# VectorE inverts the sums before the cast and adds the heads before the subtraction in slots 3 and 5 of an attention kernel

## The chip, the cores and the metric

The kernel runs on one core of a Trainium2 chip. The metric is the device time of one execution in microseconds (us), the median of several runs. Traces come from one further execution with the hardware profiler on. TensorE multiplies matrices (PE in the rows, PEld is its weight load), VectorE is DVE, ScalarE is ACT, GpSimd is POOL, and SP only starts transfers.

## What is computed

Two stages on x of 4 batches x 1024 tokens x 128 channels, all in float32. Only the first stage meets the change:

```python
x = L0_attn_x
x = x + _layernorm(_L0_attn_ref(_layernorm(x), L0_attn_weight))
x = x + _layernorm(_L0_ffn_ref(_layernorm(x), ...))      # a mixing layer, then 8 experts, the best 2 per token

def _L0_attn_ref(x, weight):                             # 16 heads of 8 channels
    y = x.reshape(b, t, 16, 8).transpose(0, 2, 1, 3)
    scores = einsum('bhtk,bhsk->bhts', y, y) / sqrt(8)
    attn = softmax(scores, axis=-1)
    o = einsum('bhts,bsc->bhtc', attn, x)                # every head weights the full 128 channels
    return o.transpose(0, 2, 1, 3).reshape(b, t, 16 * 128) @ weight
```

## The kernel before

The attention is worked in 32 pairs of heads, 8 for each batch. A loop iteration `it` (0 to 15) holds two pairs, `par` 0 and 1. A pair has 8 slots, numbered `k` 0 to 7 (`slot` 0 to 15 over both pairs). Slots 0 to 3 serve the first half of the 1024 query tokens, slots 4 to 7 the second. Each engine runs its own program in order, and semaphores tie them together. The loop bodies are written for iteration 0, then a loop for 1 to 3, then 4, 5 and 6 written out, then a loop from 7 on (`each_iteration`).

What one slot does:

- TensorE: `scores` (L615) puts four 128 x 512 score tiles into `ps_s`. It runs three slots ahead (`AHEAD = 3`) and waits for `exp_done`, the exponential of the slot before, because `ps_s` is one buffer. Then `weighted` (L653, L660) multiplies the exponentials by the values: 8 matmuls with `e_hi`, 4 with `e_lo`, into `ps_acc[half]`. The products need a high and a low part, which is why the exponential is split.
- ScalarE: the exponential (L923) of `ps_s` into `e_full`, which has two buffers, so that the one for slot g waits until slot g-2 has been subtracted (`split_done`). Then the copy of three quarters of it into `e_hi` (L929, semaphore `hi_act`). It also moves each finished half of `ps_acc` into `ctx_t` (L885).
- VectorE: the cast of the last quarter into `e_hi` (L1174, `hi_dve`), then the subtraction `e_lo = e_full - e_hi` (L1184, `split_done`). `e_hi` and `e_lo` have four buffers each (`RING = 4`).

Each pair's result is projected one pair later. TensorE's `project` (L675) runs behind `weighted` of slots 0 and 2, once for each half of the tokens, and puts its 16 matmuls into `ps_acc[1]`. VectorE's `add_heads` follows in slots 3 and 5. It waits for `proj_ready`, takes the reciprocal of the softmax sums (L1069, `z_ready`), and adds both heads into `acc` with eight instructions (L1076, `head_added`). `ps_acc[1]` is also where `weighted` of slots 4 to 7 accumulates, so slot 4 may not start before the second half has been added:

```python
if i == 0 and half == 1:
    need(pe, head_added, 4 * (2 * it + par))
```

From iteration 4 on VectorE also carries the layer norms and the mixing layer of finished rows, in small pieces behind the slots (`row_waits`, `row_work`): from iteration 6 on an addition in slot 3 (L1148) and statistics in slot 4 (L1086), for whose result slot 5 waits (`gate_step`). GpSimd turns variances into reciprocal roots (`row_root`, L534 and L536) when VectorE has put them together (L1091).

Of the kernel before, what the change touches and what calls it, by code (L numbers as in the profile page):

```python
# [21 lines left out]
ITERS = NPAIR // 2  # L22
# [26 lines left out]
AHEAD = 3  # L49
# [24 lines left out]
def need(eng, sem, value):  # L74

    if isinstance(value, int) and value <= 0:
        return
    eng.wait_ge(sem, value)

def build(nc, x, w_attn, attn_wt, gate_wt, gu_w, down_w, ln_cols, out):
# [4 lines left out]
    with ctx:  # L86
# [6 lines left out]
        def ps(name, shape):  # L93
            return ctx.enter_context(nc.psum_tensor(name, shape, F32))
# [122 lines left out]
        ps_s = ps("ps_s", [P, 4, HALF])  # L217
        ps_acc = [ps("ps_acc0", [P, 2, HALF]), ps("ps_acc1", [P, 2, HALF])]
# [95 lines left out]
        def blk(t, n):  # L314

            return t[:, bass.ds(n, 1), :].rearrange("p a c -> p (a c)")
# [14 lines left out]
        def staging_free(eng, k):  # L331

            if k in (RING - 2, RING - 1):
                eng.wait_ge(parts_stored[k - RING + 3], NVAL)

        def item(it, low, lag):

            return it - lag if low >= lag else None

        def item_rows(t, m):
            return t[:, bass.ds(m * RB, RB), :]
# [666 lines left out]
        def _(dve):  # L1009
            steps = [0]  # L1010

            def done(ins):

                steps[0] += 1
                ins.then_inc(dve_step, 1)
                dve.wait_ge(dve_step, steps[0])

            def moments(src, n):

                for i in range(n.start, n.stop):  # L1020
                    ins = dve.bn_stats(stats[:, i, :], src[:, i, :])  # L1021
                done(ins)
                for i in range(n.start, n.stop):
                    ins = dve.bn_aggr(mv[:, i, :], stats[:, i, :])
                ins.then_inc(var_ready, 1)
# [35 lines left out]
                    x_moments(3)  # L1061
            low_transposes(NB - 1)

            def add_heads(it, par, half, ps=ps_acc[1][:]):
                p = 2 * it + par
                blocks = slice(half * 4, half * 4 + 4)
                need(dve, proj_ready, 2 * p + half + 1)
                need(dve, head_added, 4 * p + 2 * half - 2)
                dve.reciprocal(z_inv[:, :, blocks], ps.rearrange("p h (n c) -> p h n c", c=C)[:, :, :, ONES]).then_inc(z_ready, 1)  # L1069
                need(dve, z_ready, 2 * p + half + 1)  # L1070
                for head in range(2):

                    need(dve, head_added, 4 * p + 2 * half + head)
                    for n in range(4):
                        rows_sum = blk(acc, (it // IPB) * TB + half * 4 + n)
                        ins = dve.scalar_tensor_tensor(rows_sum, ps[:, head, n * P:(n + 1) * P],  # L1076
                                                       z_inv[:, head, half * 4 + n:half * 4 + n + 1], rows_sum,
                                                       ALU.mult, ALU.add)
                    ins.then_inc(head_added, 1)

            def last_channel(rows):
                return dve.tensor_reduce(rows[:, :, ONES:C], rows[:, :, 0:ONES], AXX, ALU.add, negate=True)
# [17 lines left out]
            def row_waits(it, low, slot):  # L1100

                if (m := item(it, low, 4)) is not None:
                    if slot == 6:

                        need(dve, head_added, 8 * it)
                    for at, steps_before in ((7, 2), (11, 5), (12, 6), (15, 8)):
                        if slot == at:
                            need(dve, res_step, N_RES * m + steps_before)
                if (m := item(it, low, 5)) is not None and slot == 0:
                    need(dve, res_step, N_RES * m + 9)  # L1110
                if (m := item(it, low, 6)) is not None and slot in (4, 5):
                    need(dve, gate_step, N_GATE * m + slot - 3)
# [46 lines left out]
            def iteration(it, low):  # L1159
                for slot in range(2 * GROUPS):  # L1160
                    par, k = slot // GROUPS, slot % GROUPS
                    prev = (it, 0) if par else (it - 1, 1)
                    g = 16 * it + slot
                    full, hi, lo = e_full[:, k % 2], e_hi[k % RING], e_lo[k % RING]
                    if low == 0:
                        staging_free(dve, slot)
                    if low == 0 and slot == GROUPS + AHEAD:

                        dve.wait_ge(const_ready, CONSTS)
                    row_waits(it, low, slot)  # L1170
                    need(dve, exp_done, g + 1)

                    need(dve, pv_done, g - RING + 1)
                    dve.tensor_copy(hi[:, ACT_UNITS:, :], full[:, ACT_UNITS:, :]).then_inc(hi_dve, 1)  # L1174
                    if low == 0 and slot == 4:
                        dve.wait_ge(w_less_last, 1)
                        dve.tensor_reduce(w_mean[:], w_all[:], AXX, ALU.add).then_inc(w_summed, 1)
                    if slot == 6 and (m := item(it, low, 4)) is not None:
                        last_channel(item_rows(acc, m)).then_inc(res_step, 1)
                    need(dve, hi_dve, g + 1)  # L1180
                    need(dve, hi_act, g + 1)
                    if slot == 6 and (m := item(it, low, 4)) is not None:
                        need(dve, res_step, N_RES * m + 1)
                    dve.tensor_tensor(lo[:], full, hi[:], ALU.subtract).then_inc(split_done, 1)  # L1184
                    if not (low == 0 and par == 0):
                        if k in (AHEAD, AHEAD + 2):
                            add_heads(*prev, (k - AHEAD) // 2)
                    row_work(it, low, slot)

            each_iteration(dve, iteration)  # L1190

            halves_last = (slice(LAST, MID), slice(MID, NT))
# [6 lines left out]
                return zn[:, i - TAIL_GATE, :]  # L1199

            for half, n in enumerate(halves_last):
                add_heads(ITERS - 1, 1, half, ps_s[:, 2 * half:2 * half + 2, :])
                dve.wait_ge(head_added, 4 * NPAIR - 2 + 2 * half)
                done(last_channel(acc[:, n, :]))
                moments(acc, n)
# [92 lines left out]
            for c in range(NCHUNK):  # L1298
                k, n = c * CHUNK // NT, slice(c * CHUNK % NT, c * CHUNK % NT + CHUNK)
# [98 lines left out]
```

## Time and profile before

| | |
|---|---|
| median of 3 runs | 1412.1 us (1411.98 to 1414.36) |
| the profiled execution | 1411.98 us, of which the span is 1410.1 us |
| TensorE matmul busy | 1245.3 us, 88% of the span |
| VectorE busy | 1112.8 us, 79% |
| ScalarE busy | 1105.1 us, 78% |
| GpSimd busy | 306.7 us, 22% |
| mean granted TensorE clock | 0.953 of full speed |

Busy shares are means over unlike stages. The attention takes the first 1060 us or so, and the experts' part the rest. Matmuls are pipelined, so a busy TensorE is not one at its peak. What tells of a stage is which engine waits in it, and for whom.

### The profile page before, as it was taken

Reading aid. Unit: us, or ns where it says so; the run is one execution under the profiler, and the core shown is the slowest. Engines: PE = TensorE matmul, PEld = TensorE weight load, DVE = VectorE, ACT = ScalarE, POOL = GpSimd, SP = SyncE. Lnnn points to the kernel's source line nnn. Section 1 sums busy time; section 2 is a strip of 40 time slices with the busy share of each in tenths; the row PEclk is TensorE's granted clock in tenths of the full one; section 3 lists DMA queues with packets and bytes.
Section 4 is the critical chain, followed back from the end, with each engine's and each line's share of the span. In section 5 each row is a group of like instructions: output and inputs, shape, how many; then the busy total and the mean of one; then the engine's idle time right before and its main releaser. Section 6 shows DMA issues by size and latency. Waiting matters only on the chain.

```text
span 1410.1 us, 22214 instructions
## 1 busy us (share of the span) xinstructions
PE 1245.3 (88%) x6759; PEld 953.6 (68%) x6760; DVE 1112.8 (79%) x2023; ACT 1105.1 (78%) x1004; POOL 306.7 (22%) x321
## 2 busy tenths in 40 slices
PE   2899999999999999999999999999994329999970
PEld 1577777777777776777777777777673328888860
DVE  6888888888889888988888888888897883343438
ACT  5998989999989889889898989888980226666645
POOL 6400000001010110101010101011012455666644
PEclk9999999999999999999999999999997559999995
DMA  7511112332111222222212322111204001111125
GB/s 176 155 31 31 30 30 33 71 73 33 30 31 30 35 60 65 36 42 36 41 33 32 88 33 33 30 33 30 34 4 179 23 6 42 46 46 47 47 60 154
DMA packets 45887, 72.92 MB, mean 52 GB/s; under 512 B 11696, under 2 KB 32304, under 8 KB 45328
## 3 DMA queue, kind: packets, MB, share of 16 engines
q1 hardware_dynamic: 41296, 63.02, 21.5%
q0 software_dynamic: 4544, 9.32, 2.3%
q8 instruction: 24, 0.39, 0.1%
q14 instruction: 23, 0.19, 0.0%
HBM read 25.70 MB, written 11.99 MB: 27 GB/s over the span
## 4 chain that ended last, share of the span: by engine, by line
PE 65%; DVE 15%; issue 10%; ACT 7%; POOL 1%; DVEq 1%; DMA 0%; SPq 0%; ACTq 0%
PE ps_acc L653 26%; PE ps_acc L660 12%; PE ps_s L834 7%; PE ps_s L615 5%; DVE acc L1076 5%; PE ps_acc L822 4%; PE ps_acc L675 4%; ACT e_full L923 4%; ACT e_hi L929 2%; PE ps_acc L815 2%; DVE e_hi L1174 1%; DVE acc L1031 1%; DVE tile_hot L1304 1%; DVE stats L1021 1%; DVE z_t L1302 1%
## 5 line engine op out<-in xcount | busy, mean ns | idle before, releaser
L1184 DVE TENSOR_TENSOR e_lo<-e_full,e_hi 128x2048 fp32r<-128x2048 f32 x256 | 586.9, 2292 | 99.1 <-ACT e_hi L929 94.0
L923 ACT ACTIVATE e_full<-ps_s 128x2048 f32<-128x2048 f32 x256 | 481.3, 1880 | 96.7 <-PE ps_s L615 92.9
L653 PE MATMUL ps_acc<-e_hi,val_hi 128*128 128x512 f32 x1024 | 431.1, 421 | 23.4 <-DVE acc L1076 23.2
L653 PE MATMUL ps_acc<-e_hi,val_lo 128*128 128x512 f32 x1024 | 404.9, 395 | 0.0
L929 ACT ACTIVATE e_hi<-e_full 128x1536 fp32r<-128x1536 f32 x256 | 380.9, 1488 | 10.1
L660 PE MATMUL ps_acc<-e_lo,val_hi 128*128 128x512 f32 x1024 | 278.1, 393 | 0.0
L653 PEld LDWEIGHTS ps_acc<-e_hi,val_hi 128*128 128x128 f32 x1024 | 192.8, 188 | 116.3 <-issue 46.3
L660 PEld LDWEIGHTS ps_acc<-e_lo,val_hi 128*128 128x128 f32 x1024 | 192.4, 188 | 45.4
L653 PEld LDWEIGHTS ps_acc<-e_hi,val_lo 128*128 128x128 f32 x1024 | 193.6, 189 | 34.6
L1076 DVE SCALAR_TENSOR_TENSOR acc<-ps_acc,z_inv,acc 128x128 f32 (+1 forms) x496 | 139.7, 344 | 11.9 <-DVE z_inv L1069 8.3
L615 PE MATMUL ps_s<-stack_r,stack_l 32*128 32x512 f32 x1024 | 130.9, 499 | 10.6 <-ACT e_full L923 8.2
L1174 DVE CAST e_hi<-e_full 128x512 fp32r<-128x512 f32 x256 | 112.7, 440 | 22.2 <-ACT e_full L923 8.4
L534 POOL TENSOR_TENSOR var_res<-mv_res,eps_rows 128x2 f32<-128x2 f32 x24 | 6.0, 250 | 557.6 <-DVE mv_res L1091 557.6
L675 PEld LDWEIGHTS ps_acc<-w_all,ctx_t 128*128 128x128 f32 x992 | 120.3, 191 | 5.1
L675 PE MATMUL ps_acc<-w_all,ctx_t 128*128 (+1 forms) x992 | 120.6, 275 | 0.0
L1346 DVE TENSOR_TENSOR rows_lo<-zn,rows_hi 128x128 fp32r<-128x128 f32 x71 | 20.8, 293 | 117.7 <-ACT rows_hi L985 117.7
L615 PEld LDWEIGHTS ps_s<-stack_r,stack_l 32*128 32x128 f32 x1024 | 49.4, 183 | 88.9 <-issue 66.2
L985 ACT ACTIVATE zn<-ps_acc,ln_sb 128x128 f32<-128x128 f32 x71 | 32.5, 457 | 80.6 <-PE ps_acc L842 80.6
L575 POOL DMA_INDIRECT back_dram<-zn,row_of x71 | 70.0, 986 | 48.4 <-DVE zn L1351 44.0
L822 PE MATMUL ps_acc<-down_sb,gu_raw 128*128 x568 | 75.1, 275 | 0.0
L571 POOL DMA_INDIRECT zn<-zn_dram,token_of x71 | 68.9, 970 | 28.0 <-PE ps_acc L842 20.9
L885 ACT ACTIVATE ctx_t<-ps_acc 128x1024 f32<-128x1024 f32 x64 | 64.5, 1007 | 10.5 <-PE ps_acc L660 10.5
(190 smaller groups left out, 1190.4 us busy)
## 6 DMA issues: line engine op xcount, KB each, us to landing
stack_l<-xt SPq DMA_DIRECT2D x256, 64.0 KB, 2.4
stack_r<-xt SPq DMA_DIRECT2D x256, 64.0 KB, 2.5
gu_raw<-gu_w SPq DMA_DIRECT2D x1, 4096.0 KB, 12.8
val_hi<-xn_dram SPq DMA_DIRECT2D x6, 512.0 KB, 3.4
val_lo<-xn_dram SPq DMA_DIRECT2D x6, 512.0 KB, 4.4
x_sb<-x SPq DMA_DIRECT2D x4, 512.0 KB, 5.8
xn_dram<-e_hi SPq DMA_DIRECT2D x4, 512.0 KB, 4.6
down_sb<-down_w SPq DMA_DIRECT2D x1, 2048.0 KB, 17.3
```

Source lines behind the costliest of these rows:

```text
L575: pool.indirect_dma_start(back_dram[:], bass.IndirectOffsetOnAxis(row_of[:, n:n + 1], 0), y_sb[n % UNROLL], None).then_inc(y_stored[n % UN ...
L615: last = pe.matmul(ps_s[:, u, :], stack_l[par][32 * u:32 * u + 32, s * P:(s + 1) * P], stack_r[par][32 * u:32 * u + 32, half * HALF:(half ...
L653: pe.matmul(ps_acc[half][:, head, :], v[par][:, s, :], e_hi[k % RING][:, u, :], start=(i == 0 and head not in begun), stop=False)
L660: last = pe.matmul(ps_acc[half][:, head, :], val_hi[par][:, s, :], e_lo[k % RING][:, u, :], start=False, stop=(i == 3 and u >= 2))
L675: last = pe.matmul(ps_acc[1][:, head, n * P:(n + 1) * P], ctx_t[:, head, half, n * P:(n + 1) * P], head_weights(it, par, head), start=True ...
L822: last = pe.matmul(ps_y[s % 2], inner_t[s % 2][:, n * P:(n + 1) * P], down_sb[:, bass.ds(down_e, 1), n, :].rearrange("p a c -> p (a c)"), ...
L834: last = pe.matmul(ps_gu[s % 2][:, part, :], row[s], w[:, bass.ds(gu_e, 1), cols].rearrange("p a f -> p (a f)"), start=(n == 0), stop=(n = ...
L923: act.activation(e_full[:, k % 2], ps_s[:], ACT.Exp, scale=SCALE).then_inc(exp_done, 1)
L929: act.activation(e_hi[k % RING][:, 0:ACT_UNITS, :], e_full[:, k % 2, 0:ACT_UNITS, :], ACT.Copy).then_inc(hi_act, 1)
L1076: ins = dve.scalar_tensor_tensor(rows_sum, ps[:, head, n * P:(n + 1) * P], z_inv[:, head, half * 4 + n:half * 4 + n + 1], rows_sum, ALU.mu ...
L1174: dve.tensor_copy(hi[:, ACT_UNITS:, :], full[:, ACT_UNITS:, :]).then_inc(hi_dve, 1)
L1184: dve.tensor_tensor(lo[:], full, hi[:], ALU.subtract).then_inc(split_done, 1)
```

## The change

In slots 3 and 5 `add_heads` is cut in two. `invert_sums`, with the wait for the projection and the reciprocal, now comes ahead of the slot's cast. The eight additions come behind the cast and ahead of the subtraction. Nothing else is moved, and no instruction is added or removed. Behind the loops, in the tail, both parts still run one after the other.

```diff
-            def add_heads(it, par, half, ps=ps_acc[1][:]):
+            def invert_sums(it, par, half, ps=ps_acc[1][:]):
                 p = 2 * it + par
                 blocks = slice(half * 4, half * 4 + 4)
                 need(dve, proj_ready, 2 * p + half + 1)
                 need(dve, head_added, 4 * p + 2 * half - 2)
                 dve.reciprocal(z_inv[:, :, blocks], ps.rearrange("p h (n c) -> p h n c", c=C)[:, :, :, ONES]).then_inc(z_ready, 1)
+
+            def add_heads(it, par, half, ps=ps_acc[1][:]):
+                p = 2 * it + par
                 need(dve, z_ready, 2 * p + half + 1)
                 for head in range(2):
...
                     row_waits(it, low, slot)
+                    adding = k in (AHEAD, AHEAD + 2) and not (low == 0 and par == 0)
+                    if adding:
+                        invert_sums(*prev, (k - AHEAD) // 2)
                     need(dve, exp_done, g + 1)
 
                     need(dve, pv_done, g - RING + 1)
...
+                    if adding:
+                        add_heads(*prev, (k - AHEAD) // 2)
...
                     dve.tensor_tensor(lo[:], full, hi[:], ALU.subtract).then_inc(split_done, 1)
-                    if not (low == 0 and par == 0):
-                        if k in (AHEAD, AHEAD + 2):
-                            add_heads(*prev, (k - AHEAD) // 2)
                     row_work(it, low, slot)
```

VectorE, slot 3 of the first pair in the loop over iterations 1 to 3, before the change (L78 is the helper that waits, its instructions are the sequencer's):

```order
L1174 CAST e_hi<-e_full 128x512 [waits pv_done,exp_done]
L1184 TENSOR_TENSOR e_lo<-e_full,e_hi 128x2048 [waits hi_act,hi_dve]
L78 ISA
L78 ISA [waits proj_ready]
L1069 RECIPROCAL z_inv<-ps_acc 128x2x4 [waits head_added]
L1076 SCALAR_TENSOR_TENSOR acc<-ps_acc,z_inv,acc 128x128 [waits head_added,z_ready]
L1076 SCALAR_TENSOR_TENSOR acc<-ps_acc,z_inv,acc 128x128 x3
```

The same place after the change:

```order
L78 ISA
L78 ISA [waits proj_ready]
L1069 RECIPROCAL z_inv<-ps_acc 128x2x4 [waits head_added]
L78 REGISTER_ALU
L1180 CAST e_hi<-e_full 128x512 [waits pv_done,exp_done]
L1079 SCALAR_TENSOR_TENSOR acc<-ps_acc,z_inv,acc 128x128 [waits head_added,z_ready]
L1079 SCALAR_TENSOR_TENSOR acc<-ps_acc,z_inv,acc 128x128 x3
L78 REGISTER_ALU
L1079 SCALAR_TENSOR_TENSOR acc<-ps_acc,z_inv,acc 128x128 [waits head_added]
L1079 SCALAR_TENSOR_TENSOR acc<-ps_acc,z_inv,acc 128x128 x3
L1192 TENSOR_TENSOR e_lo<-e_full,e_hi 128x2048 [waits hi_act,hi_dve]
```

The wait for the projection now stands in front of the cast, and the subtraction behind all eight additions.

VectorE, slot 5 of the first pair in the loop from iteration 7 on, after the change, from the wait for the statistics of slot 4 to the first addition:

```order
L78 REGISTER_ALU
L78 REGISTER_ALU [waits gate_step]
L1069 RECIPROCAL z_inv<-ps_acc 128x2x4 [waits head_added,proj_ready]
L78 REGISTER_ALU
L1180 CAST e_hi<-e_full 128x512 [waits pv_done,exp_done]
L78 REGISTER_ALU [waits z_ready]
L1079 ISA [waits head_added]
L1079 SCALAR_TENSOR_TENSOR acc<-ps_acc,z_inv,acc 128x128
```

In this slot the reciprocal also comes to stand behind the wait for `gate_step`; before, only the cast stood there.

## Rows read from the trace of the kernel before

**Rows 1.** Busy time in two stretches; PE, PEld, DVE, ACT, POOL, then clock, DMA.

```profile
100.00:500.00 400.00, 395.27 (x2052) 292.35 (x2053) 344.84 (x510) 362.27 (x236) 17.34 (x22) 1.00 0.22 38
500.00:1060.00 560.00, 541.74 (x2841) 402.37 (x2840) 493.16 (x812) 496.36 (x341) 55.15 (x68) 1.00 0.22 39
```

**Rows 2.** Who waited for whom: us in total, times, longest us.

```profile
DVE e_lo L1184 <- ACT e_hi L929: 94.0, 119, 1.2
ACT e_full L923 <- PE ps_s L615: 92.9, 77, 2.3
...
PE ps_acc L653 <- DVE acc L1076: 23.2, 24, 1.4
```

**Rows 3.** Timeline, TensorE and ScalarE, first pair of iteration 8: start, duration.

```profile
548.19 1.95 PE L675 MATMUL ps_acc<-w_all,ctx_t 128*128 x16
...
556.82 1.95 PE L675 MATMUL ps_acc<-w_all,ctx_t 128*128 x16
...
562.12 0.51 PE L615 MATMUL ps_s<-stack_r,stack_l 32*128 32x512 f32 x4
...
563.46 1.87 ACT L923 ACTIVATE e_full<-ps_s 128x2048 f32<-128x2048 f32 x1
...
563.95 0.50 PE L653 MATMUL ps_acc<-e_hi,val_hi 128*128 128x512 f32 x1 [1.32 <-DVE acc L1076]
...
566.93 0.51 PE L615 MATMUL ps_s<-stack_r,stack_l 32*128 32x512 f32 x4
```

**Rows 4.** Timeline, TensorE, second pair of iteration 8.

```profile
581.11 1.95 PE L675 MATMUL ps_acc<-w_all,ctx_t 128*128 x16
...
595.04 0.51 PE L615 MATMUL ps_s<-stack_r,stack_l 32*128 32x512 f32 x4
...
596.39 0.51 PE L653 MATMUL ps_acc<-e_hi,val_hi 128*128 128x512 f32 x1 [0.83 <-DVE acc L1076]
```

**Rows 5.** Timeline, VectorE, slots 3 to 5 of the pair of rows 3.

```profile
552.35 2.29 DVE L1076 SCALAR_TENSOR_TENSOR acc<-ps_acc,z_inv,acc 128x128 f32 x8 [0.22 <-DVE z_inv L1069]
554.55 0.42 DVE L1148 TENSOR_TENSOR acc<-acc,mix_sb 128x256 f32 x1
555.16 0.43 DVE L1174 CAST e_hi<-e_full 128x512 fp32r<-128x512 f32 x1 [0.19 <-DVE acc L1148]
555.62 2.29 DVE L1184 TENSOR_TENSOR e_lo<-e_full,e_hi 128x2048 fp32r<-128x2048 f32 x1
557.83 0.48 DVE L1086 BATCH_NORM_STATS2 stats_gate<-acc 128x6 f32 x2
558.50 0.43 DVE L1174 CAST e_hi<-e_full 128x512 fp32r<-128x512 f32 x1 [0.19 <-DVE stats_gate L1086]
```

**Rows 6.** Timeline, handovers from engine to engine where the later one waited.

```profile
59.95 2.29 DVE L1184 TENSOR_TENSOR e_lo<-e_full,e_hi 128x2048 fp32r<-128x2048 f32 x1
...
62.27 1.88 ACT L923 ACTIVATE e_full<-ps_s 128x2048 f32<-128x2048 f32 x1 [1.07 <-DVE e_lo L1184]
...
64.20 0.50 PE L615 MATMUL ps_s<-stack_r,stack_l 32*128 32x512 f32 x4 [0.91 <-ACT e_full L923]
...
1063.61 1.95 PE L691 MATMUL ps_s<-w_all,ctx_t 128*128 128x128 f32 x16
...
1065.60 0.21 DVE L1069 RECIPROCAL z_inv<-ps_s 128x8 f32<-128x8 f32 x1 [4.66 <-PE ps_s L691]
1065.84 2.29 DVE L1076 SCALAR_TENSOR_TENSOR acc<-ps_s,z_inv,acc 128x128 f32<-128x128 f32 x8
```

**Rows 7.** Timeline, GpSimd beside a cast, and two of GpSimd's powers.

```profile
53.96 5.67 POOL L493 TENSOR_TENSOR w_all<-w_all,w_mean 128x2048 f32<-128x2048 f32 x1
...
56.07 3.84 DVE L1174 CAST e_hi<-e_full 128x512 fp32r<-128x512 f32 x1
...
505.59 1.01 POOL L536 TENSOR_TENSOR rstd_res<-var_res,minus_half 128x2 f32<-128x2 f32 x1
...
526.07 2.75 POOL L536 TENSOR_TENSOR rstd_res<-var_res,minus_half 128x2 f32<-128x2 f32 x1
```

More of the change, by code:

```diff
@@ L1201, in _ @@
             for half, n in enumerate(halves_last):
+                invert_sums(ITERS - 1, 1, half, ps_s[:, 2 * half:2 * half + 2, :])
                 add_heads(ITERS - 1, 1, half, ps_s[:, 2 * half:2 * half + 2, :])
```

## The prediction

> **What bounds the kernel now.** I read the busy times by stretch first, then the waits, then the timeline of two pairs of heads. In the attention TensorE is the bound: it is busy for 395.3 of 400 us in the stretch without row work in most of its pairs, and for 541.7 of 560 us where VectorE also carries the layer norms, at a granted clock of 1.00 in both [rows 1]. What can be won is what TensorE waits. The list of waits has one of weight: 24 times, 23.2 us in all, the first `weighted` of slot 4 waits for the last addition of heads [rows 2]. The other two waits there are long but belong to engines that are not the bound: VectorE waits 94.0 us for the copy on ScalarE, and ScalarE 92.9 us for the scores. They are slack, and they tell how far either can be made later without harm.
>
> The timeline shows where the 23.2 us lie. In the first pair of iteration 8 TensorE is through with the scores of slot 7 at 562.12 + 0.51 = 562.63 and gets to `weighted` of slot 4 at 563.95: 1.32 us lost [rows 3]. In the second pair it loses 0.83 us [rows 4]. So a full iteration with row work loses 2.15 us.
>
> **What the change moves.** VectorE's instructions stay the same ones. In slots 3 and 5 the additions come a subtraction earlier, and the subtraction comes later by the additions. The subtraction has two readers. One is the `e_lo` part of `weighted` three slots on, which has time. The other is ScalarE: the exponential two slots on overwrites the buffer that is being subtracted, so slot 7's exponential waits for slot 5's subtraction. And TensorE waits for that exponential before the scores of the next pair's slot 0, which it issues right behind `weighted` of slot 4. So a wait on the additions can turn into one on the exponential, one slot later. The whole question is how much of the 23.2 us comes back there.
>
> I walk that chain with durations taken start to start. Projection to reciprocal is 1.99 us (1063.61 to 1065.60), the reciprocal 0.24 (1065.60 to 1065.84), subtraction to the exponential that waits for it 2.32 (59.95 to 62.27), that exponential to the scores 1.93 (62.27 to 64.20) [rows 6]. Eight additions take 2.20, a cast 0.46, a subtraction 2.21 until the next instruction, the addition of the mixing layer with the wait for its own result 0.61, the statistics with theirs 0.67 [rows 5].
>
> *An ordinary pair.* From the start of the second projection: 1.99 + 0.24 + 0.46 + 2.20 + 2.32 + 1.93 = 9.14 us until the next pair's scores can start. TensorE's own way there is 562.12 - 556.82 = 5.30 for projection and slot 3's work, 0.51 for the scores, and 566.93 - 563.95 = 2.98 for `weighted`: 8.79 us [rows 3]. It waits 0.35 us, in every pair, also in those that wait for nothing now.
>
> *The first pair of an iteration with row work* (slot 3 adds the mixing layer, slot 5 waits for statistics). First projection at 548.19, reciprocal at 550.18, cast, additions, subtraction at 553.08, mixing layer 555.29, cast of slot 4 at 555.90, subtraction 556.36, statistics 558.57, reciprocal of slot 5 at 559.24. The projection was ready at 556.82 + 1.99 = 558.81, so here VectorE is late, by 0.43. Additions end at about 562.2, before TensorE asks at 562.63: the wait of 1.32 is gone. The subtraction starts at 562.14, the exponential at 564.46 instead of 563.46 [rows 3], the scores at 566.39 instead of 566.93. Of 1.32 us 0.54 are won, and TensorE waits 0.78 in the new place.
>
> *The second pair.* All is 0.54 earlier: projections at 580.57 and 589.20 (581.11 [rows 4] and the 8.63 between the two of rows 3). Reciprocal at 582.56, subtraction 585.46, statistics 587.67, cast 588.34, subtraction 588.80, end 591.01, and two small aggregations, for which I take 0.2: 591.2. The second projection is ready at 591.19, a tie. Then 7.15 us to the scores, 598.35 instead of 596.39 + 2.98 = 599.37. Of 0.83 us 0.48 are won and 0.35 stay.
>
> What is moved past the head of a slot is covered: slot 3's cast and its copy are needed by TensorE three slots later, and slot 5's exponential, which becomes 553.08 + 2.32 = 555.40, ends at 557.3, while the scores of slot 6 that wait for it stand behind the second projection of 556.82, that is after 558.7. Without that cover each 0.1 us there would be 3 us in all (30 pairs).
>
 The nearest rows are the pauses of 0.19 behind an instruction whose result the next waits for, and of 0.22 between reciprocal and additions [rows 5]. The low bound is nothing, since a cast of 0.46 now lies between reciprocal and additions and covers the second kind. The high bound is 0.44 a pair (a pause at both adds). I take 0.15, for slot 3 alone, the first kind less the handover already in the 1.99. It counts in the 17 pairs from iteration 7 to the first of 15; in iterations 1 to 3 slot 4 has slack for it.
>
> **The sum.** New waits: 11 ordinary pairs up to iteration 5 at 0.35 = 3.9; iteration 6, written out, 0.78 + 0.35 = 1.1; eight iterations (7 to 14) at 0.93 + 0.50 = 11.4; the first pair of 15, 0.93. The last pair has no scores behind it. Together 17.3 us in place of 23.2: 5.9 us won. The profiled execution took 1411.98 us, 0.1 below the median of 1412.1, so I forecast 1406 us. Without any pause 2.5 us more are won (1403.5), with 0.44 a pair 4.9 less (1411).
>
> **Rivals.**
>
> *All of it is won.* If the exponential of slot 7 is not what the scores end up waiting for, 23.2 us go: 1389 us. ScalarE's 92.9 us of slack speak for it. Against it: the slack lies before slots 4 to 6, and slot 7's exponential now starts at 563.46 with its scores ready since 562.63. It has to wait for the subtraction, and I see no way round the sum of 9.14.
>
> *Evenly exchanged.* The pauses of the sequencer stay at 0.22 in both slots, 0.44 a pair: 1411 us, no difference. For it: the pause of 0.22 is there in the rows. Against: it came behind a wait for the reciprocal, and a cast now runs meanwhile.
>
> *Slower: GpSimd gets in ahead of the cast.* In slot 12 VectorE hands a variance to GpSimd, whose power takes 1.01 us, or 2.75 when it is held up [rows 7]. Now the next cast follows at once. After the change a wait for the projection stands between, so the power may start first, and a cast can be held by GpSimd: one took 3.84 instead of 0.43 us and ended just behind a GpSimd instruction that ran from 53.96 for 5.67 us [rows 7]. That cast is in the chain, in the second pair of 12 iterations (4 to 15): up to 1.01 us each, 11 counting those with scores behind them, 11 us, 1417 us. It decides from 0.54 us an iteration on. Against it: in my walk VectorE reaches slot 5 in a tie with the projection, so the cast comes 0.24 later than now at best, and the power is the second of two GpSimd instructions.
>
> The Trainium skill (SBUF — State Buffer, Who interferes with whom) says that VectorE and GpSimd share one port pair as an exclusive lock: a cast in a two-port mode and a GpSimd instruction block each other whole, whichever issues first. The cast of 3.84 us agrees with it. By that rule the sum stays 1406 us if the cast comes first and becomes 1417 us if the power does.
>
> That the change does not do what it says is excluded by the order of VectorE's instructions.
>
> **Chances and numbers.** My forecast (waits of 15 to 20 us in the new place): 0.55. All won: 0.06. Even: 0.21. Slower: 0.18. About 0.2%, 2.8 us, is what a measurement of this kernel can tell from no change. The forecast's own range is 1403 to 1410 us and a sliver of it falls within 2.8 us; faster 0.60, same 0.23, slower 0.17. For eight times in ten I leave out the case of all won and the far end of the slower one: 1400 to 1416 us.
>
> **What the changed profile would show.** Right: the wait of `weighted` on the additions nearly gone; in its place scores (L615) waiting for the exponential about 30 times, 0.3 to 1.0 us each, 15 to 20 us in all; ScalarE's exponentials of slots 5 and 7 waiting for the subtraction; VectorE waiting for the projection ahead of the reciprocal. The walk is wrong if the scores wait less than 10 us in all, or if slot 5's reciprocal in first pairs starts at the projection's end rather than behind the statistics. The forecast fails upward if casts in slot 13 last about 1 us, or if TensorE waits more than 1.1 us a pair.

## The result, and the profile after

The changed kernel takes 1399.15 us (median of 5 runs, 1398.69 to 1399.71). The kernel before, timed beside it, takes 1412.8 us (5 runs, 1411.98 to 1414.36). The ratio is 0.990, with a 95% interval of 0.989 to 0.992. So 13.65 us are won where 6 were forecast, and the time lies just below the range of 1400 to 1416 us.

The list of waits of the changed kernel, in the columns of [rows 2]:

```profile
ACT e_full L923 <- DVE e_lo L1192: 54.6, 58, 1.7
...
DVE z_inv L1069 <- PE ps_acc L675: 52.3, 40, 2.2
...
DVE e_lo L1192 <- ACT e_hi L929: 47.7, 71, 1.1
...
ACT e_full L923 <- PE ps_s L615: 31.8, 62, 2.3
...
PE ps_s L615 <- ACT e_full L923: 17.7, 33, 2.5
```

The same list of the kernel before has this row on the scores:

```profile
PE ps_s L615 <- ACT e_full L923: 8.2, 5, 2.5
```

The wait of `weighted` on the additions, 23.2 us in [rows 2], has no row any more. In its place the scores wait for the exponential 28 times more than before, 17.7 - 8.2 = 9.5 us. The balance is 23.2 - 9.5 = 13.7 us, and 13.65 were measured. That they meet to a few hundredths is luck: the two profiled executions themselves differ by 12.2 us (spans of 1410.1 and 1397.9), and the list leaves out waits of 0.15 us and less, of which the changed kernel has two new ones. To within some 1.5 us, the gain is TensorE's waits. The slack of the other two engines went into the new chain: ScalarE, which waited 92.9 us for scores, now waits 31.8 us for them and 54.6 us for the subtraction. VectorE's 94.0 us of waiting for the copy are 47.7, and it waits 52.3 us for the projection.

Busy time of the changed kernel in the two stretches of [rows 1]:

```profile
100.00:500.00 400.00, 397.14 (x2062) 293.60 (x2058) 341.74 (x511) 363.17 (x235) 15.01 (x22) 1.00 0.22 39
500.00:1060.00 560.00, 550.92 (x2896) 410.32 (x2896) 495.31 (x837) 495.95 (x345) 36.47 (x70) 1.00 0.22 39
```

TensorE's busy time rises from 395.3 to 397.1 us in the first, and from 541.7 to 550.9 us in the second. Where the row work lies, most is won.

Iteration 8 of the changed kernel, TensorE (start, duration, operation, and the wait before it), to be read beside [rows 3, 4]:

```profile
546.43 1.95 PE L675 MATMUL ps_acc<-w_all,ctx_t 128*128 x16
...
555.07 1.95 PE L675 MATMUL ps_acc<-w_all,ctx_t 128*128 x16
...
560.37 0.51 PE L615 MATMUL ps_s<-stack_r,stack_l 32*128 32x512 f32 x4
...
564.42 0.51 PE L615 MATMUL ps_s<-stack_r,stack_l 32*128 32x512 f32 x4 [0.55 <-ACT e_full L923]
...
587.24 1.95 PE L675 MATMUL ps_acc<-w_all,ctx_t 128*128 x16
...
596.29 0.51 PE L615 MATMUL ps_s<-stack_r,stack_l 32*128 32x512 f32 x4 [0.25 <-ACT e_full L923]
```

The waits of 1.32 and 0.83 us on the additions have become 0.55 and 0.25 us on the exponential, one slot later, where the prediction looked for them. It had priced them at 0.93 and 0.50.

VectorE in the first pair of that iteration, slots 3 and 5:

```profile
548.52 0.21 DVE L1069 RECIPROCAL z_inv<-ps_acc 128x8 f32<-128x8 f32 x1 [1.21 <-PE ps_acc L675]
548.69 0.43 DVE L1180 CAST e_hi<-e_full 128x512 fp32r<-128x512 f32 x1
549.03 2.28 DVE L1079 SCALAR_TENSOR_TENSOR acc<-ps_acc,z_inv,acc 128x128 f32 x8
...
557.38 0.21 DVE L1069 RECIPROCAL z_inv<-ps_acc 128x8 f32<-128x8 f32 x1 [0.19 <-DVE stats_gate L1089]
557.55 0.43 DVE L1180 CAST e_hi<-e_full 128x512 fp32r<-128x512 f32 x1
557.89 2.28 DVE L1079 SCALAR_TENSOR_TENSOR acc<-ps_acc,z_inv,acc 128x128 f32 x8
560.09 2.28 DVE L1192 TENSOR_TENSOR e_lo<-e_full,e_hi 128x2048 fp32r<-128x2048 f32 x1
```

The order is as walked: in slot 5 the reciprocal starts behind the statistics of slot 4, not at the end of the projection. But from start to start the reciprocal takes 0.17 us and the cast 0.34, where the walk had 0.24 and 0.46 [rows 5, 6].

An ordinary pair of the changed kernel, from the second projection to the scores that wait:

```profile
364.65 1.95 PE L675 MATMUL ps_acc<-w_all,ctx_t 128*128 128x128 f32 x16
...
366.63 0.21 DVE L1069 RECIPROCAL z_inv<-ps_acc 128x8 f32<-128x8 f32 x1 [1.07 <-PE ps_acc L675]
366.76 0.38 DVE L1180 CAST e_hi<-e_full 128x512 fp32r<-128x512 f32 x1
...
367.06 2.28 DVE L1079 SCALAR_TENSOR_TENSOR acc<-ps_acc,z_inv,acc 128x128 f32<-128x128 f32 x8
...
369.25 2.28 DVE L1192 TENSOR_TENSOR e_lo<-e_full,e_hi 128x2048 fp32r<-128x2048 f32 x1
...
371.57 1.89 ACT L923 ACTIVATE e_full<-ps_s 128x2048 f32<-128x2048 f32 x1
...
373.60 0.50 PE L615 MATMUL ps_s<-stack_r,stack_l 32*128 32x512 f32 x4 [0.15 <-ACT e_full L923]
```

This is the chain whose links the prediction added up to 9.14 us: 1.98 + 0.13 + 0.30 + 2.19 + 2.32 + 2.03 = 8.95 us. TensorE's own way is 8.95 - 0.15 = 8.80 us, forecast 8.79. In place of 0.35 us it waits 0.15 here, and 0.15 to 0.25 in all eleven ordinary pairs. Two of them, of 0.15 us, are those that the list leaves out, so the new waits are 9.8 us in 30 pairs.

### The profile page after: what moved, and what is told of

It reads as the page before. It is cut to its first block, busy times and chain, and to the rows that moved or that the text cites. A ratio compares the mean times of both kernels' runs of the same rounds, so it can differ in the third digit from the quotient of the medians.

```text
span 1397.9 us, 22215 instructions
## 1 busy us (share of the span) xinstructions
PE 1246.5 (89%) x6759; PEld 954.4 (68%) x6760; DVE 1104.8 (79%) x2023; ACT 1103.2 (79%) x1004; POOL 284.8 (20%) x321
## 4 chain that ended last, share of the span: by engine, by line
PE 61%; DVE 22%; ACT 7%; issue 6%; DVEq 1%; POOL 1%; DMA 0%; ACTq 0%; SPq 0%
PE ps_acc L653 23%; PE ps_acc L660 10%; DVE e_lo L1192 8%; PE ps_s L834 7%; DVE acc L1079 6%; PE ps_acc L675 6%; ACT e_full L923 6%; PE ps_s L615 5%; PE ps_acc L822 4%; PE ps_acc L815 2%; DVE e_hi L1180 1%; DVE acc L1031 1%; DVE tile_hot L1310 1%; DVE stats L1021 1%; DVE z_t L1308 1%
## 5 line engine op out<-in xcount | busy, mean ns | idle before, releaser
L1192 DVE TENSOR_TENSOR e_lo<-e_full,e_hi 128x2048 fp32r<-128x2048 f32 x256 | 586.2, 2290 | 52.8 <-ACT e_hi L929 47.7
L923 ACT ACTIVATE e_full<-ps_s 128x2048 f32<-128x2048 f32 x256 | 480.7, 1878 | 87.4 <-DVE e_lo L1192 54.6
L615 PE MATMUL ps_s<-stack_r,stack_l 32*128 32x512 f32 x1024 | 130.9, 499 | 20.4 <-ACT e_full L923 17.7
```

The lines of the kernel that those rows point to most:

```text
L615: last = pe.matmul(ps_s[:, u, :], stack_l[par][32 * u:32 * u + 32, s * P:(s + 1) * P], stack_r[par][32 * u:32 * u + 32, half * HALF:(half ...
L923: act.activation(e_full[:, k % 2], ps_s[:], ACT.Exp, scale=SCALE).then_inc(exp_done, 1)
```

## The experiments

Two theories stood against each other after the result. **The waits for the own result:** the two prices in the walk were read from rows in which the later instruction waits for a semaphore that the earlier one sets. In the changed order reciprocal and cast have no such wait between them, so both are cheaper. **The cover:** the walk's prices hold, and something that it did not see, such as slot 3's order or slack of ScalarE, hides the rest. In the diffs - is the changed kernel and + the experiment. All were timed beside the kernel before, which took 1412.93 us (9 runs) for the first four and 1412.76 us (9 runs) for the last four.

**The waits put back.** VectorE's order stays. The cast waits for the reciprocal, the first addition for the cast.

```diff
                     if adding:
                         invert_sums(*prev, (k - AHEAD) // 2)
+                        need(dve, z_ready, 2 * (2 * prev[0] + prev[1]) + (k - AHEAD) // 2 + 1)
...
                     if adding:
+                        need(dve, hi_dve, g + 1)
                         add_heads(*prev, (k - AHEAD) // 2)
```

> The changed kernel with two waits of VectorE on its own results put back, the order unchanged: the cast of slots 3 and 5 waits until the reciprocal is written, and the first addition until the cast is. Theory: the walk of the prediction was right and its prices of 0.24 us (reciprocal to next) and 0.46 us (cast to next) held a wait for the own result that the new order no longer has (0.17 and 0.35 in the changed trace). Then the two gaps come back to about 0.24 and 0.46 or more, the scores behind slot 4 of the pair before wait 0.3 to 0.4 us in ordinary pairs and about 0.8 or 0.9 in first pairs with row work, 15 to 19 us in all instead of about 10, and the time is 1404 to 1408 us. Rival: the gain above the forecast came from elsewhere (GpSimd's shorter powers, TensorE's own stream). Then the time stays within 1.5 us of the changed kernel's 1399.2 us.

Measured: 1421.33 us (1421.15 to 1421.64), ratio to before 1.006 (1.0047 to 1.0075). VectorE, in an iteration that is written out and in a loop with a run-time index:

```profile
370.51 0.21 DVE L1069 RECIPROCAL z_inv<-ps_acc 128x8 f32<-128x8 f32 x1 [0.77 <-PE ps_acc L675]
370.75 0.43 DVE L1181 CAST e_hi<-e_full 128x512 fp32r<-128x512 f32 x1
371.21 2.29 DVE L1079 SCALAR_TENSOR_TENSOR acc<-ps_acc,z_inv,acc 128x128 f32<-128x128 f32 x8
...
631.03 0.21 DVE L1069 RECIPROCAL z_inv<-ps_acc 128x8 f32<-128x8 f32 x1 [0.19 <-DVE stats_gate L1089]
631.43 0.43 DVE L1181 CAST e_hi<-e_full 128x512 fp32r<-128x512 f32 x1 [0.19 <-DVE z_inv L1069]
632.10 2.29 DVE L1079 SCALAR_TENSOR_TENSOR acc<-ps_acc,z_inv,acc 128x128 f32 x8 [0.24 <-DVE e_hi L1181]
```

In the written-out iteration the two gaps are 0.24 and 0.46 us again, to the hundredth what the prediction used, in place of 0.13 and 0.30. Ordinary pairs of the written-out iterations now wait 0.43 to 0.46 us, where the links above with these two prices give 1.98 + 0.24 + 0.46 + 2.19 + 2.32 + 2.03 - 8.80 = 0.42. That is the theory, shown link by link. GpSimd's powers of slot 12 stay short here (0.89 to 0.92 us), so they did not carry the gain. The size was missed: in the loops the gaps become 0.40 and 0.67 us, with 0.19 and 0.24 of idle time in front, so a slot there costs 0.56 us more than the change and not 0.19. From iteration 7 on the scores wait 1.12 to 1.15 us in nearly every pair, and `weighted` another 0.44 to 0.48 us in first pairs. The list of waits:

```profile
PE ps_s L615 <- ACT e_full L923: 34.8, 35, 2.5
...
PE ps_acc L653 <- DVE acc L1079: 4.1, 9, 0.5
```

Two waits that hold up nothing but VectorE's next instruction cost 22 us and turn the gain into a loss of 8. That the sequencer's work on the run-time value makes the difference between 0.24 and 0.40 is likely, but not shown: no run separates it.

**Slot 5 alone.** Slot 3 gets the order of before.

```diff
-                    if adding:
+                    if adding and k != AHEAD:
                         invert_sums(*prev, (k - AHEAD) // 2)
...
-                    if adding:
+                    if adding and k != AHEAD:
                         add_heads(*prev, (k - AHEAD) // 2)
...
                     dve.tensor_tensor(lo[:], full, hi[:], ALU.subtract).then_inc(split_done, 1)
+                    if adding and k == AHEAD:
+                        invert_sums(*prev, (k - AHEAD) // 2)
+                        add_heads(*prev, (k - AHEAD) // 2)
```

> Slot 5 in the new order, slot 3 in the old one. Theory: what frees TensorE is slot 5 alone, since slot 4 of the matmuls waits for slot 5's additions; slot 3's new order only makes VectorE wait for the first projection ahead of its cast and so brings it late to slot 5 in first pairs with row work. With slot 3 as before, VectorE reaches slot 5 there before the second projection is ready (558.50 against 558.81 in the frame of rows 3), the wait of the scores falls from 0.56 to about 0.2 us, others stay at 0.22 to 0.25: 3 to 4 us faster than the changed kernel, 1395 to 1397 us. Rival: the earlier additions of slot 3 carry part of the gain (they free the bank for the second projection). Then it is slower than the changed kernel, 1402 us or more.

Measured: 1399.16 us (1398.2 to 1401.27), ratio 0.990 (0.9886 to 0.9916): the time of the whole change, not 2 to 4 us less. VectorE in slot 3 and at slot 5 of a first pair, whose projection starts at 611.26:

```profile
613.46 2.29 DVE L1192 TENSOR_TENSOR e_lo<-e_full,e_hi 128x2048 fp32r<-128x2048 f32 x1 [1.06 <-ACT e_hi L929]
...
622.24 0.21 DVE L1069 RECIPROCAL z_inv<-ps_acc 128x8 f32<-128x8 f32 x1 [0.19 <-DVE stats_gate L1089]
```

Slot 3's subtraction waits 1.06 us for ScalarE's copy, nearly as long as VectorE waits for the projection with the change (1.21). It comes to slot 5 at 622.24 - 611.26 = 10.98 us behind the projection, against 557.38 - 546.43 = 10.95 with the change. So with slot 5 in the new order slot 3's order is neutral, slot 5 carries the whole gain, and no hidden cover lies in slot 3.

**Slot 3 alone.** The diff is the last one with `==` and `!=` exchanged.

> Slot 3 in the new order, slot 5 in the old one. Theory: nothing is won, and VectorE comes to slot 5 about 0.3 us later than before, so that the wait of slot 4's matmuls on the additions grows by about 0.3 us a pair: 28 to 35 us of it instead of 23, and 1415 to 1422 us, slower than before. Rival (slot 3 carries part of the gain): faster than before by 3 us or more, 1409 us or less.

Measured: 1449.11 us (1447.59 to 1450.33), ratio 1.026 (1.0241 to 1.0269). It is slower, as expected, but far beyond 1415 to 1422 us. The wait is the one of before, doubled, as its list of waits has it:

```profile
PE ps_acc L653 <- DVE acc L1079: 46.0, 31, 2.0
```

That is 22.8 us more than 23.2, and explains 22.8 of 36.2 us. VectorE comes to slot 5 later by more than twice the expected 0.3 us: in first pairs of the loop from iteration 7 on its reciprocal starts 5.00 us behind the second projection in place of 4.35, in second pairs 4.60 to 4.62 (4.87 in iteration 7) in place of 3.87. The rest is TensorE's clock. Windows of 4.5 us, each from the end of a long wait (columns as in [rows 1]):

```profile
580.55:585.05 4.50, 4.50 (x21) 3.28 (x22) 4.20 (x9) 3.21 (x3) 1.14 (x2) 1.00 0.67 96
647.36:651.89 4.53, 4.53 (x12) 3.31 (x12) 4.23 (x9) 2.22 (x2) 1.14 (x2) 0.62 0.64 103
...
613.73:618.20 4.47, 4.47 (x21) 3.25 (x22) 4.21 (x6) 3.54 (x3) 0.00 (x0) 1.00 0.66 102
```

Behind the wait of 1.98 us that ends at 647.36 the mean granted clock is 0.62, between its levels of 1.2 and 2.4 GHz, and TensorE gets 12 matmuls done in the time of 21. The same stands behind nine of the ten waits of 1.83 to 1.99 us. Behind one of them, of 1.96 us (580.55), and behind those of 1.56 to 1.58 us (613.73 is one) the clock stays at 1.00. A slot's `weighted` up to the next scores takes 4.53 us there in place of 2.98, so nine times 1.55 = 14.0 us, against 13.4 to be explained.

**The cast first.** The cast needs neither the projection nor the reciprocal, so it can stand ahead of the wait for the projection, in both slots.

```diff
-                    if adding:
-                        invert_sums(*prev, (k - AHEAD) // 2)
                     need(dve, exp_done, g + 1)
                     need(dve, pv_done, g - RING + 1)
                     dve.tensor_copy(hi[:, ACT_UNITS:, :], full[:, ACT_UNITS:, :]).then_inc(hi_dve, 1)
...
                     if adding:
+                        invert_sums(*prev, (k - AHEAD) // 2)
                         add_heads(*prev, (k - AHEAD) // 2)
```

> Both slots: cast first, then the wait for the projection, reciprocal, additions, subtraction. Only the additions ahead of the subtraction are left of the change; the reciprocal stands right ahead of them again. Theory: where VectorE waits for the projection anyway (ordinary pairs) the cast is out of the chain, and the wait of the scores falls from 0.22 to about 0.1 us or nothing; where it comes late (pairs with row work, in loops) the gap of 0.42 between reciprocal and additions is back, and with the cast it takes 0.77 instead of 0.51 us, so those waits grow by about 0.2. Sum: within 2 us of the changed kernel, 1397 to 1402 us. Rival: inverting early is itself worth something, 1404 us or more without it.

Measured: 1399.79 us (1398.55 to 1401.14), ratio 0.991 (0.9894 to 0.9924), no difference. Under it lie two of opposite sign. In the ordinary pairs the chain is shorter by the cast and the waits of 0.15 to 0.25 us are gone. In the loop from iteration 7 on reciprocal and additions are neighbours again, the second waits for the first, and the handover costs 0.42 to 0.45 us. With the cast ahead of them slot 5 of a first pair takes 0.78 us to the additions in place of 0.51. First pairs wait 0.74 to 0.88 us and second ones 0.36 to 0.41 (0.64 in iteration 7), in all:

```profile
PE ps_s L615 <- ACT e_full L923: 18.6, 22, 2.5
```

**Only the reciprocal early.** The additions go back behind the subtraction, the reciprocal stays ahead of the cast.

```diff
-                    if adding:
-                        add_heads(*prev, (k - AHEAD) // 2)
...
                     dve.tensor_tensor(lo[:], full, hi[:], ALU.subtract).then_inc(split_done, 1)
+                    if adding:
+                        add_heads(*prev, (k - AHEAD) // 2)
```

> Only the reciprocal goes ahead of the cast; the additions stay behind the subtraction, as in the kernel before. By the walk with the handovers measured after the change, heads end 1.99 + 0.15 + 0.30 + 2.21 + 2.28 = 6.9 us after the second projection, and TensorE asks for them after 5.8: a wait of about 1.1 us for the additions in nearly all 30 pairs, 33 us in place of 23.2, so about 1422 us (1415 to 1430), the wait back at the first matmul of slot 4 and none for the exponential. The rival, that only the early reciprocal counts and the place of the additions does not, would give about 1399.

Measured: 1447.11 us (1446.86 to 1447.8), ratio 1.025 (1.0232 to 1.026). The place of the additions decides, as the theory says, but the expected 1422 us was too low. TensorE, at the end of a first pair's wait, and the list of waits:

```profile
648.97 0.50 PE L653 MATMUL ps_acc<-e_hi,val_hi 128*128 128x512 f32 x1 [1.80 <-DVE acc L1079]
```

```profile
PE ps_acc L653 <- DVE acc L1079: 45.7, 31, 1.8
```

Ordinary and second pairs wait 1.25 to 1.36 us (1.58 in one; 1.1 expected), first pairs 1.80 to 1.84, since VectorE is late for slot 5 there. Of 34.35 us 45.7 - 23.2 = 22.5 are waits. The rest, 11.9 us, is the clock again: it falls behind eight of the nine waits of 1.80 to 1.84 us, and 8 x 1.55 = 12.4 (one of them cost 1.32).

**The mixing layer's addition early.** It moves from the end of slot 3 to its head, where VectorE waits 1.21 us for the first projection.

```diff
+                    if slot == 3 and (m := item(it, low, 6)) is not None:
+                        need(dve, mix_copied, m + 1)
+                        dve.tensor_tensor(item_rows(acc, m), item_rows(acc, m), mix_sb[:], ALU.add).then_inc(gate_step, 1)
                     if adding:
                         invert_sums(*prev, (k - AHEAD) // 2)
```

> The change, with the addition of the mixing layer moved from the end of slot 3 to its head, where VectorE waits 1.2 us for the first projection. If slot 5 of a first pair is late because VectorE carries that addition between the two projections, its reciprocal then starts with the second projection, the wait of the scores in first pairs with row work falls from 0.56 to the 0.24 of the others, and nine times 0.32 = 2.9 us are won: about 1396.3 us (1395 to 1398). The rival, that the first pair's wait is a cost of the loop (register reads behind waits) and not of the row work, leaves it at 1399.

Measured: 1396.27 us (1395.89 to 1396.34), ratio 0.988 (0.9869 to 0.9899). VectorE at slot 5 of the first pair of iteration 8, and the list of waits:

```profile
556.87 0.21 DVE L1069 RECIPROCAL z_inv<-ps_acc 128x8 f32<-128x8 f32 x1 [0.45 <-PE ps_acc L675]
```

```profile
PE ps_s L615 <- ACT e_full L923: 15.1, 35, 2.5
```

The reciprocal now waits for the projection and no longer for the statistics, and first pairs wait 0.22 to 0.25 us (0.31 in iteration 15). 17.7 - 15.1 = 2.6 us of waits, 2.9 us of time. This confirms the walk's step that in first pairs VectorE is late by the row work that lies between the two projections.

**Cast first in the iterations up to 6 alone.**

```diff
-                    if adding:
+                    if adding and low == ROW_LAST:
                         invert_sums(*prev, (k - AHEAD) // 2)
...
                     if adding:
+                        if low != ROW_LAST:
+                            invert_sums(*prev, (k - AHEAD) // 2)
                         add_heads(*prev, (k - AHEAD) // 2)
```

> Cast first in the iterations whose numbers are fixed or that have no row work throughout (up to iteration 6), the order of the change in the loop from 7 on. Each half does what it did alone: no wait of the scores in the ordinary pairs (11 to 12 times 0.22 = 2.5 us less than the change), 0.56 and 0.24 in the loop: about 1397 us (1396 to 1398.5). The rival, that the end of the first iterations only hands the time on, gives 1399.

Measured: 1397.49 us (1396.12 to 1398.6), ratio 0.989 (0.9878 to 0.9908). The intervals of this and of the change overlap, so the time by itself would not decide. The scores' waits do, 2.2 us less than with the change:

```profile
PE ps_s L615 <- ACT e_full L923: 15.5, 22, 2.5
```

**Both fillings of VectorE's wait.** Cast first everywhere. Besides, the mixing layer's addition stands at the head of slot 3, and slot 11's statistics between cast and reciprocal.

```diff
-                    if adding:
-                        invert_sums(*prev, (k - AHEAD) // 2)
+                    if slot == 3 and (m := item(it, low, 6)) is not None:
+                        need(dve, mix_copied, m + 1)
+                        dve.tensor_tensor(item_rows(acc, m), item_rows(acc, m), mix_sb[:], ALU.add).then_inc(gate_step, 1)
...
+                    if slot == 11 and (m := item(it, low, 4)) is not None:
+                        row_moments("res", lambda n: blk(x_sb, m * RB + n), res_step)
                     if adding:
+                        invert_sums(*prev, (k - AHEAD) // 2)
                         add_heads(*prev, (k - AHEAD) // 2)
```

> The cast goes ahead of the wait for the projection, then reciprocal, additions, subtraction; besides, the addition of the mixing layer stands at the head of slot 3 and the statistics of slot 11 between cast and reciprocal, in time that VectorE otherwise waits. If the chain from the second projection to the scores is reciprocal, additions, subtraction, exponential, and nothing else is late, it is shorter by the cast (0.30) and longer by the longer handover to the additions (0.2 to 0.25): ordinary pairs wait nothing, first pairs 0.2 to 0.35, second pairs 0.15 to 0.35, 5 us in all in place of 17.7 less the 8.2 that other pairs always wait: about 1393 to 1396 us. The rival, that cast first costs in loops by itself (the waits of 0.74 and 0.36 with cast first alone), gives 1398 to 1400.

Measured: 1393.36 us (1391.78 to 1393.66), ratio 0.986 (0.9846 to 0.9876), the best version. Its list of waits:

```profile
PE ps_s L615 <- ACT e_full L923: 11.3, 22, 2.5
```

Of the 9.5 us of new waits 11.3 - 8.2 = 3.1 are left: nothing in ordinary pairs (0.08 in one), 0.17 to 0.26 from iteration 7 on, in first and second pairs alike.

In all but the two kernels in which the clock falls, the time differs from that of before by what these waits of TensorE differ by, within 0.9 us: 13.65 and 13.7 us with the change, 16.5 and 16.3 with the mixing layer's addition early, 19.4 and 20.1 in the best version.

## Why the forecast was wrong

**What held.** TensorE's waits are what can be won: they fall by 13.7 us and the time by 13.65. The wait on the additions goes and one on the exponential takes its place, in 30 pairs as forecast. Slot 5 of first pairs is late behind the statistics, and second pairs are a tie: the reciprocal at 589.22 is 1.98 us behind the projection of 587.24. The prices of the other links held within 0.1 us: projection to reciprocal 1.98 (1.99), additions 2.19 (2.20), subtraction to exponential 2.32 (2.32) in the written-out pair and 2.39 in the loop, exponential to scores 2.03 (1.93) and 1.94.

**The step that failed** is the pricing of the two links that the change creates, "the reciprocal 0.24" and "a cast 0.46". They were read from rows where the next instruction waits for this one's result: additions that need the reciprocal [rows 6], and a subtraction that needs the cast [rows 5]. In the changed order the reciprocal is followed by a cast that doesn't need it, and the cast by additions that don't need it. The gaps are 0.13 and 0.30 us in written-out iterations, 0.17 and 0.34 to 0.37 in the loops. With the waits put back they were 0.24 and 0.46 again in written-out iterations. Neither price was given a lower bound, though the prediction asked in the next part what a wait for an own result costs, and used it only upward, as a pause: its best case, 1403.5 us, still held both prices. Its own sign of a wrong walk, waits below 10 us in the new place, came true with 9.8.

For the cast, a row with the right dependence stood in the trace of before. In slot 6 a reduction follows it that does not need it (first pair of iteration 8):

```profile
564.09 0.43 DVE L1174 CAST e_hi<-e_full 128x512 fp32r<-128x512 f32 x1
564.43 0.41 DVE L1082 TENSOR_REDUCE acc<-acc  x1
```

That is 0.34 us from start to start, and 0.31 to 0.35 in all twelve iterations that have it. The reciprocal is followed by the additions each time, so for it there was no such row.

What it did to the sum of 17.3 us, against the 9.8 measured:

- The 11 ordinary pairs: 3.9 forecast, 2.2 measured. In the five written-out ones 0.27 us come off by the two prices, and 0.10 go on by the link from exponential to scores; in the six of the loop 0.19 come off and 0.08 go on.
- Iteration 6: 1.1 forecast, 0.4 measured.
- Iterations 7 to 14: 11.4 forecast, 6.5 measured. A first pair passes both slots, so twice 0.19 come off by the two prices, 0.05 by the pause (below), and 0.08 go on by the links to the exponential and the scores, 2.39 and 1.94: 0.58 in place of 0.93, and 0.55 to 0.57 measured. In a second pair 0.16 come off by the two prices, 0.08 go on in the same way, and the pause of 0.15 in slot 3 does not count, since slot 5 waits for the projection: 0.27 in place of 0.50, and 0.24 to 0.25 measured (0.38 in iteration 7).
- First pair of 15: 0.9 forecast, 0.65 measured.

Over all pairs, by this reckoning, the two prices take about 8 us off, the pause 1.7, and the links to the exponential and the scores put 2.6 on: about 10 us, close to the 9.8.

**The pause of the sequencer** was priced at 0.15 us, in slot 3 of the 17 pairs from iteration 7 on. In slot 3 of the first pair of iteration 8 the reciprocal starts 548.52 - 546.43 = 2.09 us behind the projection, so the pause is 0.10: right in kind. Its high case, 0.44 a pair, is what the waits put back brought about and exceeded.

The Trainium skill (VectorE: DVE Perf Modes, The DRAIN you can't avoid) reports eight copies in a row that took the same time with a semaphore behind each as with one behind the last, so that the semaphore costs nothing extra there. With the waits put back it does cost here: 0.11 us behind a reciprocal and 0.16 behind a cast, more in the loops, 22 us in all. Here the measurement decides.

**The rivals.** *All of it is won* failed by the 9.5 us that came back; the best version comes within 5 us of its 1389. *Evenly exchanged* would have needed the pauses in both slots. *Slower* did not come about: in all twelve iterations the cast of slot 13 takes 0.38 to 0.46 us. Slot 13 of iteration 8, GpSimd and VectorE of the changed kernel:

```profile
589.22 0.21 DVE L1069 RECIPROCAL z_inv<-ps_acc 128x8 f32<-128x8 f32 x1
...
589.39 0.46 DVE L1180 CAST e_hi<-e_full 128x512 fp32r<-128x512 f32 x1
589.64 0.75 POOL L536 TENSOR_TENSOR rstd_res<-var_res,minus_half 128x2 f32<-128x2 f32 x1
589.76 2.27 DVE L1079 SCALAR_TENSOR_TENSOR acc<-ps_acc,z_inv,acc 128x128 f32 x8
```

The same two engines in the kernel before:

```profile
591.39 2.29 DVE L1184 TENSOR_TENSOR e_lo<-e_full,e_hi 128x2048 fp32r<-128x2048 f32 x1
```

```profile
591.49 2.75 POOL L536 TENSOR_TENSOR rstd_res<-var_res,minus_half 128x2 f32<-128x2 f32 x1
```

The cast starts ahead of the power here and takes 0.46 us, so it is held by 0.03 us at most. In iterations 4 to 6 the power does start first, by 0.08 us, and the cast is not held there either, so the rival's second step fails too:

```profile
335.53 0.70 POOL L536 TENSOR_TENSOR rstd_res<-var_res,minus_half 128x2 f32<-128x2 f32 x1
335.61 0.40 DVE L1180 CAST e_hi<-e_full 128x512 fp32r<-128x512 f32 x1
```

In iteration 8 the power is shorter than before, 0.75 us in place of 2.75. It now lies beside additions, whose first input is in PSUM, and not beside a subtraction with both inputs in SBUF. The Trainium skill (SBUF — State Buffer, Who interferes with whom) says that a VectorE operation with two SBUF inputs contends with GpSimd's reads. Both rows agree. All twelve powers of slot 12 took 2.75 us before and take 0.69 to 0.75 now; two of slot 7 went the other way, from 0.72 and 0.69 to 2.84 and 2.81 us, and now start just behind a subtraction (316.08 behind one of 316.04).

## What to carry to other kernels

Read the price of a link from a row with the same dependence: in this kernel the gap between two instructions of one engine was longer when the second waited for the first, and a reordering that puts an independent instruction between them won that too. The trace may hold such a row even before the change, as slot 6 did here for the cast. When work is moved into an in-order engine, look for what else could fill the wait that now stands at its head; here that won another 5.8 us. And undo each half of a change: one half carried everything, and the other half alone cost 36 us.

## What the runs showed of the hardware

- With a wait for its result behind it, a reciprocal takes 0.24 us from start to start in place of 0.13, and a cast 0.46 in place of 0.30, although the engine works in order anyway. In loops with a run-time index it is 0.40 in place of 0.17, and 0.67 in place of 0.34.
- From iteration 7 on TensorE's granted clock was 0.62 to 0.65 in the mean of the 4.5 us behind 17 of 19 waits of 1.80 to 1.99 us, and 1.00 behind all nine of 1.56 to 1.58 us. A fall cost 1.55 us (one 1.32), nearly as much as its wait. Why two of the 19 were spared stays open.
